# Edge attention: the softmax weights in spare PSUM columns instead of SBUF

### Which function is being tuned?

```python
def _message_passing(h, src, tgt, et, Wq, bq, Wk, bk, Wv, bv, Ee, Wo, bo, n_nodes):
    Q = (h @ Wq.T + bq).reshape(-1, H, DH)          # H = 4 heads, DH = 64
    K = (h @ Wk.T + bk).reshape(-1, H, DH)
    V = (h @ Wv.T + bv).reshape(-1, H, DH)
    scores = jnp.einsum('ehd,egd->ehg', Q[src], K[tgt]) / jnp.sqrt(jnp.float32(DH))
    attn = jax.nn.softmax(scores, axis=-1)
    msg = jnp.einsum('ehg,egd->ehd', attn, V[tgt]).reshape(-1, HID)
    msg = msg + Ee[et]
    proj = msg @ Wo.T + bo
    return jax.ops.segment_sum(proj, src, num_segments=n_nodes)
...
hidden = x @ Win.T + b_in
for l in range(N_LAYERS):                           # 3 rounds
    m = _message_passing(hidden, src, tgt, edge_types, Wq[l], ...)
    hidden = jax.nn.relu(_layer_norm(hidden + m, ln_g[l], ln_b[l]))
```

### What was edited?

`att`, the softmax weights of a batch (64 numbers per partition), was an SBUF tile of its own. Now each of the two PSUM tiles of the sums is 320 columns wide instead of 256, the sums keep the first 256 and the last 64 hold the weights, so that the weights have two buffers that alternate with the batch. VectorE writes the weights there, and its product with the one-hots reads them there; the one-hots and the product stay in SBUF.

```diff
-        sc, ex, att = sb("sc", [P, QB, G, G]), sb("ex", [P, QB, G, G]), sb("att", [P, QB, G, G])
+        sc, ex = sb("sc", [P, QB, G, G]), sb("ex", [P, QB, G, G])
...
-        ps_g = [pb(f"psg{i}", [P, QB, HN]) for i in range(2)]
+        ps_ga = [pb(f"psg{i}", [P, QB * HN + QB * G * G]) for i in range(2)]
+        ps_g = [v[:, 0:QB * HN].rearrange("p (u n) -> p u n", u=QB) for v in ps_ga]
+        att = [v[:, QB * HN:].rearrange("p (u g h) -> p u g h", u=QB, g=G) for v in ps_ga]
...
-                    dve.tensor_tensor(att[:, :, :, :], ex[:, :, :, :], tot[:, :, :].unsqueeze(2).broadcast_to([P, QB, G, G]),
+                    dve.tensor_tensor(att[r % 2], ex[:, :, :, :], tot[:, :, :].unsqueeze(2).broadcast_to([P, QB, G, G]),
                                       ALU.mult).then_inc(s["att"], 1)
...
                     dve.tensor_tensor(mix[:, r % 2], hot[:, bass.ds(b * QB, QB), :].unsqueeze(2)
                                       .broadcast_to([P, QB, G * G, NBS]),
-                                      att[:, :, :, :].rearrange("p u g h -> p u (g h)").unsqueeze(3)
+                                      att[r % 2].rearrange("p u g h -> p u (g h)").unsqueeze(3)
                                       .broadcast_to([P, QB, G * G, NBS]), ALU.mult).then_inc(s["mix"], 1)
```

### Where does the old version spend its time?

How to read it: one execution, slowest core, us unless ns; L and a number is a source line. 1 busy time by engine, 2 the same in 40 slices (tenths; PEclk the granted TensorE clock), 3 DMA queues, 4 the chain that set the end, 5 groups by cost and what they waited for, 6 DMA issues and landing times. The chain is left out here.

```text
span 7284.5 us, 179506 instructions
## 1 busy us (share of the span) xinstructions
PE 4321.9 (59%) x60555; PEld 3475.4 (48%) x60555; DVE 5184.5 (71%) x12108; ACT 1183.6 (16%) x2828; POOL 4463.2 (61%) x3974
## 2 busy tenths in 40 slices
PE   0000388885245546788877788876888885355541
PEld 0000266663134435677765677764777764133331
DVE  6999877777445565677765677755777755688877
ACT  0000022220011111122210222210222211122210
POOL 5888777777177730777751777741777740577720
PEclk9999999995555558999998999998999997555555
DMA  0000000001144433666613666614676510344420
GB/s 30 1 4 1 2 1 1 1 1 27 30 123 131 131 85 110 182 201 193 185 34 118 188 198 192 175 31 125 191 201 193 165 27 10 98 111 111 110 63 18
DMA packets 708570, 691.60 MB, mean 95 GB/s; under 512 B 234981, under 2 KB 589355, under 8 KB 708165
## 3 DMA queue, kind: packets, MB, share of 16 engines
q0 software_dynamic: 227328, 446.06, 22.5%
q1 hardware_dynamic: 480846, 240.51, 11.9%
HBM read 766.03 MB, written 77.58 MB: 116 GB/s over the span
## 5 line engine op out<-in xcount | busy, mean ns | idle before, releaser
L1669 POOL DMA_INDIRECT kvring<-kvtab,oth x1776 | 1973.5, 1111 | 822.5 <-issue 420.4
L1069 POOL DMA_INDIRECT e_hg<-htab,oth_d x992 | 1014.9, 1023 | 817.4 <-issue 763.5
L1720 PE MATMUL ea_pss<-ea_qb,ea_kT 128*128 128x128 f32 x7104 | 1020.5, 277 | 0.0
L1720 PEld LDWEIGHTS ea_pss<-ea_qb,ea_kT 128*128 128x128 f32 x7104 | 946.3, 194 | 16.3
L1764 ACT ACTIVATE ea_kT<-ea_pst 128x512 f32<-128x512 f32 x888 | 482.0, 594 | 2013.4 <-PE ea_pst L1708 1984.2
L1708 PE MATMUL ea_pst<-ident,kvring 128*128 128x128 f32 x3552 | 488.2, 281 | 464.7 <-DMA kvring<-kvtab,oth 464.3
L241 POOL DMA_INDIRECT steps<-or_rec,or_rplacei x392 | 567.5, 1448 | 135.0 <-issue 135.0
L1708 PEld LDWEIGHTS ea_pst<-ident,kvring 128*128 128x128 f32 x3552 | 385.5, 142 | 543.0 <-DMA kvring<-kvtab,oth 332.3
L1804 DVE TENSOR_REDUCE ea_sc<-ea_pss 128x64 f32<-128x1024 f32 x444 | 540.8, 1218 | 53.1 <-PE ea_pss L1720 53.0
L1832 DVE TENSOR_TENSOR ea_mix<-ea_hot,ea_att 128x1024 f32<-128x1024 f32 (+1 forms) x444 | 544.9, 1227 | 0.2
L1731 PE MATMUL ea_psg<-ea_mix,kvring 128*64 128x64 f32 x14208 | 518.1, 227 | 12.8 <-DVE ea_mix L1832 12.8
(11 more groups left out here) (506 smaller groups left out, 8332.7 us busy)
## 6 DMA issues: line engine op xcount, KB each, us to landing
ea_qb<-qtab SPq DMA_DIRECT2D x1776, 64.0 KB
qtab<-at_qst SPq DMA_DIRECT2D x75, 512.0 KB, 3.3
kvring<-kvtab,oth POOLq DMA_INDIRECT x1776
e_stack<-ohtab SPq DMA_DIRECT2D x744, 32.0 KB
kvtab<-at_kvst SPq DMA_DIRECT2D x75, 256.0 KB, 2.7
e_hg<-htab,oth_d POOLq DMA_INDIRECT x992
ea_mk<-mtab SPq DMA_DIRECT2D x444, 3.0 KB
htab<-Hd SPq DMA_DIRECT2D x2, 3200.0 KB, 11.6
```

The lines of the kernel that those rows point to most:

```text
L1069: pool.indirect_dma_start(out=hg[:, b % RING, u, :], out_offset=None, in_=htab, in_offset=bass.IndirectOffsetOnAxis(ap=oth[:, b * 4 + u:b ...
L1669: pool.indirect_dma_start(out=kv[:, b % R, u, :], out_offset=None, in_=kvtab, in_offset=bass.IndirectOffsetOnAxis(ap=oth[:, b * QB + u:b * ...
L1720: mm = pe.matmul(ps_s[r % 2][:, u, k * 2 * HN:(k + 1) * 2 * HN], kT[:, r % 2, u, k, :], qb[:, r, u, :], start=False, stop=True, skip_group ...
```

### What were the times without the change?

| what | value |
|---|---|
| time, median of 3 runs | 7294.34 us (7294.27 to 7296.85) |
| the profiled execution: time, span | 7286.34 us, 7284.5 us |
| busy share of the span: PE, DVE, ACT, POOL | 59%, 71%, 16%, 61% |
| gathers of keys and values (L1669, GpSimd): count, mean | 1776, 1111 ns |
| product that writes `ea_mix` (L1832, VectorE): count, mean | 444, 1227 ns |
| first and last start of L1832 | 2953.1 us, 5932.1 us |

### What did the forecast say?

The prediction took GpSimd's four gathers per batch to bound the attention stage, at 5.59 us per batch. Freed gathers would save 165 to at most 197 us, taken as 175 us, giving 7120 us, range 7075 to 7195.

### Did it help?

Change in run time: -2.5%.

The kernel with the change takes 7122.87 us (7110.56 to 7126.17, 4 runs), and the kernel before beside it 7295.6 us, about 173 us less. These medians stand in a ratio of 0.9763; the ratio on record for the runs is 0.9753, with a 95% interval of 0.9735 to 0.9772.

The account below looks back on a forecast made before the run.

Parts of the forecast that it names:

- GpSimd sets the pace: Attention stage: GpSimd issues four gathers per batch, idle only 0.30 us for each next issue, 5.59 us per batch.
- VectorE has room: Attention stage: VectorE waits 0.93 us per batch for the exponential; its loop, 4.76 us after the change, fits below 5.22 us.
- The price on VectorE: VectorE's loop in the attention stage: 0.1 us more per batch allowed for the product's input in PSUM.
- The rival: Product making ea_mix at half rate with mixed sources: VectorE's loop 5.9 us, 133 us added, 7427 us; slower had chance 0.04.
- The bound: GpSimd's 1776 gathers, mean 1.111 us, falling to 1.00 us each: at most 197 us removed.
- The prediction's other figure: GpSimd's gathers: 165 us removed, reckoned from the mean of 1.093 us in the 700 us stretch.
- The choice of 175 us: Whole kernel: gain taken as 175 us, allowing for ramps and for DMA that carries more per microsecond.

### Why was the prediction right?

The prediction was 7120 us, range 7075 to 7195; measured 7122.87 us.

- **Main cause.** The product of the one-hots with the weights read both inputs from SBUF and held off the gathers that GpSimd wanted to start meanwhile; with the weights in PSUM it doesn't. The gathers' busy time fell from 1973.5 to 1800.4 us, 173.1 us, and the kernel's time by 173 us. With the weights put back in SBUF, in two buffers and with all else of the change kept, the kernel took 7297.93 us, a ratio to before of 0.9998 (0.9989 to 1.0008). With half of the product from PSUM and half from SBUF it took 7150.55 us, and gathers were held in the SBUF halves alone. A held gather is one that took over 1.05 us, and what it took over 1.00 us is its loss. The Trainium skill, SBUF — State Buffer, Who interferes with whom, says that VectorE instructions with two SBUF inputs contend with GpSimd instructions that read SBUF, and those with at most one, outside the modes that use two ports, don't. The trace agrees: of the gathers that started well inside a half (at least 0.05 us in, at least 0.2 us left), all 124 were held in the halves with two SBUF inputs and none of 187 in the halves with one.
- **The holds account for the times.** The kernel before, the kernel with the weights put back in SBUF, the kernel before with its product cut into two halves, and the one with half of the product from PSUM took 173, 175, 89 and 28 us more than the changed kernel's 7122.87 us. Their held gathers lost 172, 176, 88 and 27 us.
- **That GpSimd sets the pace** was read from gathers that follow each other with only the 0.30 us of the next issue between them. It held: over the changed kernel and the four variants that were run the time followed the gathers' busy time almost one for one. Busy 1977.3 us went with 7297.93 us, 1890.7 with 7211.53, 1829.1 with 7150.55, 1800.8 with 7118.21 and 1800.4 with 7122.87; the difference is 5317 to 5323 us in each.
- **That VectorE has room** was read from its 0.93 us of waiting per batch in the middle of a round. It held: its idle time ahead of the softmax's sum `ea_tot`, nearly all of it the wait for the exponential, fell from 409.6 to 245.8 us over the kernel, that is, it gave back (409.6 - 245.8) / 444 = 0.37 us per batch as the batches came 173.1 / 444 = 0.39 us faster. Cutting the product in two on the changed kernel, which makes the pair 1.28 us long in place of 1.22 us, left the time at 7118.21 us.
- **The price on VectorE was mis-sized.** The prediction allowed up to 0.1 us more per batch for reading the weights from PSUM; the product went from 1227 to 1221 ns, the weights' own instruction from 217 to 224 ns, together 0.001 us more. As VectorE doesn't set the pace, the miss didn't move the forecast. The rival, a product that runs at half its rate with one input in PSUM (7427 us), fell with the 1221 ns.
- **The bound was mis-sized.** The most that could be gained was put at 1776 x 0.111 = 197 us, from the mean of all gathers, 1.111 us, and 1.00 us for a freed one. That mean holds the first gather of each round, three in all, 10.2 to 10.3 us each in both kernels and 30.7 us together. Without them the mean is (1973.5 - 30.7) / 1773 = 1.096 us before and (1800.4 - 30.7) / 1773 = 0.998 us after; the difference makes 173 us, and all of it came. The prediction's other figure, 165 us from the mean of 1.093 us in the middle of a round, was 8 us low.
- **The choice of 175 us between these two was in part luck.** It allowed for ramps and for a busier DMA, and no run shows a cost of either. In the kernel before, the gathers that weren't held took 0.998 us in the mean, and those of the changed kernel 0.998 us as well, while the DMA moved 156 and 166 GB/s over the rounds. The idle time between gathers didn't grow: it went from 822.5 to 818.7 us. A bound that was too high and a discount without a cost behind it nearly cancelled.

### What carries over to other kernels?

Where GpSimd's DMA issues are the pace of a stage, lay its durations beside VectorE's instructions: issues that grow only inside long VectorE instructions with two SBUF inputs can be freed by moving the smaller input to PSUM, and the gain to expect is their excess over the undisturbed duration, with rare long ones (first issues) left out of the mean. Where there is no room in PSUM, shorter instructions help, since a hold ends with the instruction: here the product in two halves, with all inputs in SBUF, brought 88 us (7299.8 to 7211.53), half of what PSUM brought. Both should pay only as long as VectorE has a wait to give; that is an inference, as no run here took VectorE past that point.

### What did the runs show of the hardware?

- A held gather lost what was left of the instruction less about 0.13 us (median over the held ones, before and with the weights put back). In the kernel before, a gather that started with 0.99 us of the product left took 1.86 us, so it lost 0.86 us. So a gather can be told to have been held by its end: for all 330 held ones of the kernel before it came 0.86 to 0.89 us after the product's end.
- Only the start of a gather matters. One that began just ahead of a product with two SBUF inputs ran through it at 1.00 us, and the product beside it took its usual 1.23 us; this is the timeline of the kernel before:

```profile
3508.41 1.00 POOL L1669 DMA_INDIRECT kvring<-kvtab,oth  x1 [0.30 <-issue]
3508.43 1.23 DVE L1832 TENSOR_TENSOR ea_mix<-ea_hot,ea_att 128x1024 f32<-128x1024 f32 x1
```

Over the three rounds of that kernel 370 gathers were under way when a product began. None of them took over 1.05 us, and these products took 1.23 us in the mean like the others. Nor were 16 gathers held that began at most 0.04 us after a product.

- A hold doesn't carry over to a second instruction that follows at once. With the product cut in two, both halves reading SBUF alone, the 176 held gathers that began in a first half all ended 1.55 to 1.58 us after its start, which is 0.86 to 0.89 us after the end of that half (0.69 us). None took over 1.53 us in the three rounds, where one long product held some to 2.05 us.
